# Feature interactions on one core: dense rows copied tile by tile, transfers queued in pairs, loads five tiles ahead

**Profile.** One profiled execution on the slowest core, in us unless ns is written; L12 is line 12 of the kernel. 1 busy time (PEld: TensorE's weight loads), 2 busy tenths in 40 slices (PEclk: granted clock), 3 DMA queues, 4 the chain that ended last, 5 costly groups with the idle time before them and its releaser, 6 DMA issues.

```text
span 1211.5 us, 81259 instructions
## 1 busy us (share of the span) xinstructions
PE 825.2 (68%) x36096; PEld 778.2 (64%) x36096; DVE 448.4 (37%) x642; ACT 504.7 (42%) x769; POOL 439.4 (36%) x3206
## 2 busy tenths in 40 slices
PE   4687676766776677766775767667667676776762
PEld 4677666666666666666675757567667666665662
DVE  2344333433433333333333333334343343433331
ACT  2355343433434444443444434434344343443431
POOL 0354333433433334334333333333333433433342
PEclk8899888888989888888888888988898898887986
DMA  9599999979999999999999999999899999999997
GB/s 391 227 396 405 424 414 367 419 296 423 415 358 419 351 420 387 399 416 349 418 386 393 417 361 418 357 403 418 306 423 366 411 424 367 418 354 418 414 365 271
DMA packets 53515, 466.05 MB, mean 385 GB/s; under 512 B 4352, under 2 KB 20736, under 8 KB 20736
## 3 DMA queue, kind: packets, MB, share of 16 engines
q1 hardware_dynamic: 53504, 465.91, 95.6%
HBM read 226.49 MB, written 247.79 MB: 391 GB/s over the span
## 4 chain that ended last, share of the span: by engine, by line
DMA 67%; SPq 21%; PE 6%; issue 3%; POOL 1%; ACT 0%; DVE 0%; POOLq 0%; DVEq 0%
DMA out_dram<-row_buf 65%; SPq L104 16%; SPq L99 5%; PE turned_ps L131 3%; DMA row_buf<-sparse_dram 2%; PE gram_ps L146 2%; SPq L107 1%; POOL row_buf L249 1%; ACT gram L218 0%; DVE gram_rows L181 0%; DVE emb_t L176 0%; SPq L112 0%; ACT emb_t L209 0%; SPq L103 0%; SPq L98 0%
## 5 line engine op out<-in xcount | busy, mean ns | idle before, releaser
L131 PE MATMUL turned_ps<-ident,row_buf 128*128 128x128 f32 x3328 | 516.5, 326 | 333.6 <-DMA row_buf<-sparse_dram 321.5
L249 POOL COPY row_buf<-gram_rows 128x25 f32<-128x25 f32 (+24 forms) x3200 | 438.7, 202 | 755.2 <-DVE gram_rows L181 755.2
L131 PEld LDWEIGHTS turned_ps<-ident,row_buf 128*128 128x128 f32 x3328 | 477.8, 172 | 352.3 <-issue 342.6
L209 ACT COPY emb_t<-turned_ps 128x384 f32<-128x384 f32 x512 | 281.0, 549 | 530.1 <-PE turned_ps L131 529.5
L176 DVE COPY emb_t<-turned_ps 128x512 f32<-128x512 f32 (+1 forms) x512 | 319.2, 643 | 313.7 <-PE turned_ps L131 312.0
L146 PEld LDWEIGHTS gram_ps<-emb_t 128*32 128x32 f32 x32768 | 300.4, 109 | 60.9 <-issue 49.7
L146 PE MATMUL gram_ps<-emb_t 128*32 128x25 f32 x32768 | 314.0, 193 | 32.6 <-issue 15.2
L181 DVE STREAM_TRANSPOSE gram_rows<-gram 128x800 f32<-128x800 f32 x128 | 129.4, 1011 | 430.1 <-ACT gram L218 430.1
L218 ACT COPY gram<-gram_ps 128x400 f32<-128x400 f32 x256 | 222.4, 869 | 148.1 <-PE gram_ps L146 144.2
L209 ACT ACT_TABLE_LOAD x1 | 1.3, 1283 | 9.6 <-PE turned_ps L131 9.6
L192 DVE MEMSET emb_t<- 128x768 f32 x2 | 1.4, 698 | 1.3 <-PEq L262 1.2
## 6 DMA issues: line engine op xcount, KB each, us to landing
out_dram<-row_buf SPq DMA_DIRECT2D x128, 1826.5 KB, 26.1
row_buf<-sparse_dram SPq DMA_DIRECT2D x128, 1664.0 KB, 21.7
out_dram<-dense_dram SPq DMA_DIRECT2D x16, 512.0 KB
```

What stands on the lines that cost most here:

```text
L131: last = nc.tensor.transpose(at, row_buf[:, u, f * D:(f + 1) * D], ident[:, :])
L209: nc.scalar.copy(dst, src).then_inc(gathered[c % TBANKS], 1)
L249: last = nc.gpsimd.tensor_copy(row_buf[:, u, at:at + NL - f], gram_rows[u % 2][:, f, f + 1:NF])
```

**Starting point.**

| | before |
|---|---|
| time, median of 3 runs | 1212.06 us (1211.83 to 1216.19) |
| time of the profiled execution | 1213.29 us |
| its span | 1211.5 us |
| busy PE / PEld / DVE / ACT / POOL | 825.2 / 778.2 / 448.4 / 504.7 / 439.4 us |
| transfer queue q1, share of 16 engines | 95.6% |
| moved, mean rate | 466.05 MB, 385 GB/s |
| mean granted TensorE clock | 0.867 |

**Computes.**

```python
# sparse_features (16384, 26*128) f32, dense_features (16384, 128) f32
B = sparse_features.shape[0]
emb = sparse_features.reshape(B, 26, 128)
gram = jnp.einsum('bfd,bgd->bfg', emb, emb)
interactions = gram[:, _IU, _JU]          # triu_indices(26, k=1): 325 pairs
return jnp.concatenate([sparse_features, interactions, dense_features], axis=1)   # (16384, 3781)
```

**Patch.** The dense rows are copied one tile at a time, right behind the tile's own store: 128 transfers of 128 rows in place of 16 of 1,024 rows. The transfers of two tiles are issued together: store, dense, store, dense, and then two loads. The loads run five tiles ahead of the stores and not six. The compute engines' programs are as before.

```diff
--- before.py
+++ after.py
@@ -10,7 +10,7 @@
 QUAD = 32
 NQUAD = P // QUAD
 SLOTS = 8
-AHEAD = 6
+AHEAD = 5
 BANK = 512
 CHUNKS = 8
 
@@ -40,8 +40,7 @@
 
     sparse_t = sparse.rearrange("(t p) n -> t p n", p=P)
     out_t = out.rearrange("(t p) n -> t p n", p=P)
-    dense_g = dense.rearrange("(g b) n -> g b n", g=groups)
-    out_g = out.rearrange("(g b) n -> g b n", g=groups)
+    dense_t = dense.rearrange("(t p) n -> t p n", p=P)
 
     with ExitStack() as ctx:
         def sb(name, shape):
@@ -98,13 +97,19 @@
                     sp.wait_ge(stored[u], 16 * g)
                 sp.dma_start(row_buf[:, u, 0:sparse_w], sparse_t[g * SLOTS + u]).then_inc(loaded[u], 16)
 
+            def store(g, u):
+                sp.wait_ge(packed[u % 2], START + earlier(g, u) + 1)
+                sp.dma_start(out_t[g * SLOTS + u][:, 0:row_w], row_buf[:, u, :]).then_inc(stored[u], 16)
+                sp.dma_start(out_t[g * SLOTS + u][:, row_w:], dense_t[g * SLOTS + u]).then_inc(dense_copied, 16)
+
             def group(g, first=False, last=False):
-                for u in range(SLOTS):
-                    sp.wait_ge(packed[u % 2], START + earlier(g, u) + 1)
-                    sp.dma_start(out_t[g * SLOTS + u][:, 0:row_w], row_buf[:, u, :]).then_inc(stored[u], 16)
-                    if not (first and u + AHEAD < SLOTS or last and u + AHEAD >= SLOTS):
-                        load(g, u + AHEAD)
-                sp.dma_start(out_g[g][:, row_w:], dense_g[g]).then_inc(dense_copied, 16)
+                for v in range(0, SLOTS, 2):
+
+                    store(g, v)
+                    store(g, v + 1)
+                    for u in (v, v + 1):
+                        if not (first and u + AHEAD < SLOTS or last and u + AHEAD >= SLOTS):
+                            load(g, u + AHEAD)
 
             for u in range(SLOTS):
                 load(0, u, first=True)
@@ -114,7 +119,7 @@
             group(groups - 1, last=True)
             for u in range(SLOTS):
                 sp.wait_ge(stored[u], 16 * groups)
-            sp.wait_ge(dense_copied, 16 * groups)
+            sp.wait_ge(dense_copied, 16 * tiles)
 
         @block.tensor
         def _(pe):
```

**After the run.** The edit cost 7.8% of the run time.

| | before | after |
|---|---|---|
| time, median | 1212.82 us (1211.83 to 1216.19) | 1308.41 us (1308.24 to 1308.61) |
| ratio to before, 95% interval | | 1.0783 (1.0761 to 1.0805) |
| span of the profiled execution | 1211.5 us | 1306.8 us |
| queue q1, share of 16 engines | 95.6% | 90.0% |
| the same in us of span (share x span) | 1158 busy, 53 idle | 1176 busy, 131 idle |

The account below looks back on a forecast made before the run. The prediction took the kernel to be bound by its transfers, with the queue taking 95.6% of the DMA engines' span. It summed 1212 - 26 + 3 = 1189 us and predicted 1188 us, range 1174 to 1214.

Parts of the forecast that it names:

- 26 us gained behind the dense copy: In 15 groups, the long issue behind the dense copy leaves engines short, 1.75 us lost each; small pieces save 26 us.
- 3 us lost at the start: At the kernel's start, load 8 now follows store 3 and not store 2, which may cost 3 us.
- the bytes stay: In all transfers, cutting the dense copies into 128 pieces leaves the bytes moved unchanged; no time was charged for it.
- with about 5 to 9 us to spare: In each pair, 18.9 us of queued transfers cover the 13.7 us until a tile is packed, sparing 5 to 9 us.
- TensorE's 68% busy time: Over the whole span, TensorE is busy 825.2 of 1211.5 us, so no compute engine sets the end.
- The strongest way to the other side: Queue dry 2 us or more per pair, or slower short rows and store runs; about 1225 us; chance of slower 0.13.

**Why the prediction was wrong.**

The prediction said 1188 us, from 26 us gained behind the dense copy and 3 us lost at the start. The kernel took 1308.4 us.

**The dense pieces: right mechanism, net effect too large.** The forecast was that a copy of 1,024 short rows blocks the next store's issue (13.76 us) and leaves the engines 1.75 us idle in each of 15 groups. With only the copies cut into pieces, that issue was gone and idle time of the engines fell from 53 to 29 us, 24 us against the 26 forecast. But their packets then took 18 us longer in all (busy 1158 to 1176 us), and the kernel gained only 0.4% (1205.65 us, where the kernel before took 1210.1 beside it). The packet records show where: rows of loads took 565 ns in place of 531, rows of stores 552 in place of 564, and dense rows 28 in place of 33. The step that failed here is "the bytes stay": the same bytes didn't take the same time.

**The lead of five tiles: left out of the sum.** With alternating transfers and dense pieces the kernel took 1.8% more with loads five ahead than with six (ratios 1.0141 and 0.9963); four ahead made no further difference (1.0150).

**The pairing: the main cause, and the step that failed.** The prediction called it covered, "with about 5 to 9 us to spare", and charged 3 us. With the pairing undone alone the kernel took 1224.2 us, so it costs 84 of the 96 us (78 by the ratios). The spare was counted for the first tile of a pair only: 13.7 us from TensorE's start to the end of the pack, against the 18.9 us that a pair's transfers take. The two loads of the next pair stand behind the second store, and so behind both tiles: in the changed kernel TensorE starts at 597.52, the first store is issued at 610.55 and the second at 617.22, 19.7 us later, and nothing is left to spare. Yet that wait is not itself the loss, since the paired transfers took 1323.4 us with no store waiting for a pack. Further, the forecast treated the sixteen DMA engines as one queue whose packets have fixed durations, and read TensorE's 68% busy time as proof that no compute engine sets the end. Neither holds. The strongest way to the other side, as it was worded, a queue that runs dry for 2 us in each pair, described what is seen from outside (0.28 and 0.06 of the engines busy in two windows of 1 us in one pair) but priced it at 1225 us. That sum is wrong: 2 us in each of 64 pairs is 128 us, which on the forecast's 1189 gives 1317, and 2.4 us gives 1343. Priced rightly it would have come close to the measured time. What it names is still a consequence; the cause is in the next paragraphs.

**What sets the pace.** One of the sixteen DMA engines is late by up to the time of a pair of loads (7.8 us in the pair above, 593.10 to 600.90). It is never idle as far as the records tell: between 120 and 1150 us no moment has all sixteen idle. In the middle of the changed kernel its packets can be told apart, since it still stores while fifteen others load, or the reverse. It loads in 507 ns a row like the others, but its store rows take 735 ns on average, where half of all store rows take 553 or less. Per pair it has 16 rows of each: 16 x 0.507 + 16 x 0.735 + about 0.4 us of dense rows (16 of 28 ns) is 20.3 us, and the pairs of loads are issued 20.3 us apart. The other fifteen wait for it, since TensorE started on the first load of that pair only 0.6 us after the late engine's last row of it, and 4.4 us after they were done with both loads. This fits that a pack 2.9 us shorter was worth at most 8 us, and that loads issued six ahead only landed later.

**Why that engine is late.** Its slow store rows are those in flight during TensorE's bursts of products, 256 small matmuls with 256 weight loads in about 2.5 us. Between 125 and 1075 us of the changed kernel, with the bursts moved by 0.2 us (about the best match), its store rows took 963 ns when they lay mostly in a burst and 615 ns outside (945 and 624 without moving them); all 128 that took over 850 ns overlapped one. Three runs bound the cause. The same paired transfers took 1116 us with no compute; 1323 us with the compute running beside them on other buffers and no store waiting for it; and 1149.9 us with all engines coupled as in the changed kernel but each tile's 256 products replaced by two large ones (which aren't the reference's), where the late engine's store rows took 589 ns in bursts and 595 outside. There the same sum gives 16 x 0.502 + 16 x 0.593 + 0.4 = 17.9 us a pair, 1147 us for 64, against a span of 1146.8 us. So the waits on the pack didn't cost, and the traffic of the copies, moves and packs didn't cost much (1149.9 us against 1116 with no compute); the 256 small products a tile cost 158 us of the paired kernel's time.

**Why pairs suffer more than alternation.** In the alternating kernel with loads five ahead the late engine was mostly loading when a burst came: 255 of its rows in bursts were loads, at 541 ns against 503 outside, and 38 were stores, at 933 against 590. In the paired kernel it was 2 loads and 170 stores. The paired order puts two tiles' stores of that engine under the bursts in every round. About 3.6 such rows a pair (170 over the 47 pairs of that stretch) at some 350 ns more each is 1.3 us, and 64 pairs make 81 us. But the alternating kernel pays too: 0.8 stores a pair at 343 ns and 5 loads at 38 ns more are some 0.5 us, 30 us in all. So the phases account for an estimated 50 of the 78 to 84 us. That the phases are the reason is read from the traces; no run shifted the bursts against the stores without changing something else. Nor was the alternating kernel run with few products.

**What stays open.** By what way the small products slow one engine is not shown, nor whether it is their number or the amount that TensorE reads from SBUF for them (fourteenfold by the estimate from the shapes); no run changed one without the other. Why loads six ahead made the paired kernel slower (1358.8 us) was not isolated either; in that run, too, the late engine's 135 store rows of over 850 ns all overlapped bursts. Last, in most pairs all sixteen engines show store rows of some 1,078 ns at the same time. Between 125 and 1075 us, store rows over 1,000 ns number 797 in the changed kernel, 616 with the pairing undone, 305 with few products and 19 with the dense pieces alone. Where they come from is open, and a part of the late engine's 2.4 us a pair (20.3 against 17.9) may lie in them.

**What to carry to other kernels.**

Read a transfer-bound kernel by its slowest DMA engine and not by their mean: here fifteen engines were done with both loads of a pair at 593.10 us and TensorE started on the first at 597.52, and a DMA share of 0.06, about 1/16, in a window of 1 us betrayed the one engine that the others waited for. Before reordering a queue, follow the path to its last store and not to the first, and time its transfers three ways: alone, with the compute beside them but uncoupled, and coupled; here that took the blame off both the order and the waits, and the test with few large products then found a cause worth 158 us. The paired kernel took 158 us longer with 256 tiny products a tile than with two large ones, though TensorE was busy for only 66% of its span, so fewer and larger products may be the better change to try before any order of the queue.

**What the runs showed of the hardware.**

- The same 465.92 MB in the same 55,296 packets took 1116 us with no compute, 1149.9 us with compute of few TensorE instructions (3,840 matmuls), and 1308.4 us with many (36,096). Half of the rows of 13,312 bytes took 498 to 502 ns or less and half of the rows of 14,612 bytes 546 to 553 ns or less, in every run.
- Rows that the late engine stored suffered from the bursts (963 against 615 ns); rows that it loaded in the alternating kernel suffered little (541 against 503 ns).
- Half of the store issues on SyncE took 0.345 us or less in the kernel before, and the longest, behind 1,024 short rows, 17.0 us; in the changed kernel and with the dense pieces alone no store issue took over 0.65 us.
- Small dense pieces removed the dry spell (idle time of the engines 53 to 29 us) but lengthened load rows from 531 to 565 ns with loads six ahead.
